# First depthwise taps on ScalarE, a gate of fewer steps, and a projection that begins with the lower rows

## The diff under test

- The first of the nine taps of each half map, a multiplication without an addition, is made by ScalarE (new step `tap`). VectorE makes the other eight.
- The gate's first layer is split: the contributions of all sums but the last are added by `se1a`, the last by `se1`. The bias of the second layer is now a row of its weights, tanh reads the bank directly, the factor 0.5 is folded into `w_proj`, and (1 + tanh) x w_proj is made chunk by chunk, each with its own signal to TensorE.
- The projection, and what follows it up to the store of a half of the tiles, begins with the lower half (`turned`); the first tap of `conv0_1` waits for three projections and no longer for six.
- Every place in TIMES is new, and so is the order on each engine.

```diff
+    def turned(t):
+        return (t + NTH) % NT
...
-        elif name == "se2":
-            pe.wait_ge(sem["se_vector"], at(3 * i + 1))
+        elif name == "se2":
+            pe.wait_ge(sem["se_scalar"], at(2 * i + 2))
...
+                late = N_S2 - 1
+                if name == "se1a":
+                    pe.wait_ge(sem["activated2"], at(N_S2 * a + late))
+                    pe.wait_ge(sem["t_activated2"], at(N_TC * (a + 1)))
+                    pe.wait_ge(sem["se_scalar"], at(2 * a - 1))
+                    for j, k in enumerate(chunk_of):
+                        if j != late:
+                            mm(SE1P, SE1[:, k, :], SUMS[:, j:j + 1], start=(j == 0), stop=False)
+                else:
+                    pe.wait_ge(sem["activated2"], at(N_S2 * (a + 1)))
+                    mm(SE1P, SE1[:, chunk_of[late], :], SUMS[:, late:late + 1], start=False, stop=True)\
+                        .then_inc(sem["se_matmul"], 1)
...
-                    last = mm(ring[bank][:, k:k + 1], SE2[:, 128 * k:128 * k + 128], S1, start=True, stop=True)
+                    last = columns(ring[bank][:, k:k + 1], SE2[:, 128 * k:128 * k + 128], S1)
...
-                if arg[0] == 0:
-                    pe.wait_ge(sem["se_vector"], at(3 * (a + 1)))
                 wait_bank(pe, prev)
                 for k in range(NCH + 1):
-                    weights = WPS[:, k if k < NCH else NCH + h, :]
-                    maps = conv(k, h) if k < NCH else ACC4
+                    if r == 0 and (h == 0 or k == NCH):
+                        pe.wait_ge(sem["se_vector"], at((NCK + 1) * a + (k + 1 if h == 0 else NCK + 1)))
+                    weights = WPS[:, k if k < NCH else NCH + 1 - h, :]
+                    maps = conv(k, 1 - h) if k < NCH else ACC4
...
+            elif name == "tap":
+                k, h = arg
+                m = n if k == 0 else a
+                src = mid_rows((k + (k == 0) + parity) % 2, HALF * h, HALF, c=0)
+                act.wait_ge(sem["activated1"], at(expanded_tiles(m, k, NT - 1 if h else NTH)))
+                if k <= 1:
+                    act.wait_ge(sem["projected"], at(NPR * (m - 1) + NTH - 1 if h else NPR * m))
+                f(rows(conv(k, h)), src, ACT.Identity, scale=WDW[:, k, 0:1]).then_inc(sem[f"tapped{h}"], 1)
...
-            elif name == "se3":
-                act.wait_ge(sem["se_vector"], at(3 * a + 1))
-                f(GATE[:, 1, :], GATE[:, 0, :], ACT.Tanh, scale=0.5).then_inc(sem["se_scalar"], 1)
+            elif name == "se2":
+                act.wait_ge(sem["se_matmul"], at(2 * a + 2))
+                act.wait_ge(sem["se_vector"], at((NCK + 1) * a))
+                f(GATE[:, :], ring[bank][:, 0:NCK], ACT.Tanh, scale=0.5).then_inc(sem["se_scalar"], 1)
...
                 if j == 0:
                     dve.wait_ge(sem["activated1"], at(expanded_tiles(m, k, NT - 1 if h else NTH)))
-                    if k <= 1:
-                        dve.wait_ge(sem["projected"], at(NPR * m))
-                    v.tensor_scalar(acc, src, WDW[:, k, j:j + 1], None, ALU.mult).then_inc(convolved, 1)
+                    dve.wait_ge(sem[f"tapped{h}"], at(tapped(m, k, h)))
...
-            elif name == "se2":
-                dve.wait_ge(sem["se_matmul"], at(2 * a + 2))
-                v.tensor_tensor(GATE[:, 0, :], ring[bank][:, 0:NCK], BSE2[:, :], ALU.add).then_inc(sem["se_vector"], 1)
             elif name == "se3":
                 dve.wait_ge(sem["se_scalar"], at(2 * a + 2))
-                v.tensor_scalar(GATE[:, 2, :], GATE[:, 1, :], 0.5, 0.5, ALU.mult, ALU.add)\
-                    .then_inc(sem["se_vector"], 1)
-                dve.wait_ge(sem["se_vector"], at(3 * a + 2))
                 dve.wait_ge(sem["projected"], at(NPR * a))
-                v.tensor_tensor(WPS[:, 0:NCK, :], WP[:, 0:NCK, :],
-                                GATE[:, 2, :].unsqueeze(2).to_broadcast([128, NCK, C]), ALU.mult)
-                v.tensor_scalar(WPS[CW:128, NCK, :], WP[CW:128, NCK, :], GATE[CW:128, 2, NCH:NCK], None, ALU.mult)\
-                    .then_inc(sem["se_vector"], 1)
+                for k in (*range(NCH), NCK, NCH):
+                    p0, p1, g = (CW, 128, NCH) if k == NCK else (0, CW, k) if k == NCH else (0, 128, k)
+                    v.scalar_tensor_tensor(out=WPS[p0:p1, k, :], in0=WP[p0:p1, k, :], scalar=GATE[p0:p1, g:g + 1],
+                                           in1=WP[p0:p1, k, :], op0=ALU.mult, op1=ALU.add).then_inc(sem["se_vector"], 1)
```

Of the new places, those of VectorE after the gate (a later one is a later turn; the tap numbers `dw` belong to the next image, the rest to this one, whose places have 10000 more):

```diff
-        "dw 0 1": (8759, 9328, 9453, 9691, 9806, 9869, 9928, 9984, 10404),
-        "x1": (18335, 18383, 18462, 18673, 18745, 19096), "rstd 0": (19837,),
+        "dw 0 1": (8659, 8670, 8672, 8814, 8881, 8968, 9219, 9220),
+        "x1": (18453, 18490, 18545, 18756, 18793, 18878), "rstd 0": (19076,),
+        "tap 0 1": (8634,), "tap 1 0": (9651,), "tap 1 1": (10939,), "tap 2 0": (13115,), "tap 2 1": (13844,),
```

More of the change, by code:

```diff
@@ L53 @@
     "SP": {
[L54 to L64, removed]
+        "load_x": (-535, 1745, 2268, 2940, 3238, 3978, 4064, 4252),
@@ new lines @@
+        "reload_x": (4379, 4748, 4860, 6938, 8913, 10149, 10502, 11916), "rstd_a": (5167,),
+        "fetch_a": (5472, 5630, 6137, 6547, 6709, 6794, 6939, 6991),
+        "save_s": (7459, 7709, 7882, 8057, 9449, 10988, 11808, 12436), "texp 0": (7587, 8424, 8763, 9560),
+        "texp 1": (10503, 10677, 10874, 10942), "texp 2": (11052, 11790, 11997, 12262),
+        "texp 3": (13187, 13646, 14264, 14285), "fetch_s": (17395, 18286, 18353, 18507, 19027, 19546, 19810, 19923),
+        "rstd 0": (19941,), "fetch 0": (19947, 20118, 20176, 20338, 20349, 20573, 20898, 21021), "rstd 1": (22358,),
@@ L65 @@
+        "fetch 1": (22503, 22601, 22639, 22810, 22908, 23116, 23357, 23454),
+        "shift": (24393, 24530, 24778, 25051, 25356, 25979, 26393, 26646), "rstd 2": (31022,),
+        "fetch 2": (31041, 31112, 31684, 31731, 33765, 33856, 34114, 34187),
+        "store": (34614, 34718, 35066, 37663, 37802, 37824, 39036, 39744),
     },
     "PE": {
-        "center_a": (3466, 3575, 3867, 4035, 4303, 4675, 4868, 5475),
-        "var_a": (3868, 4065, 4181, 4394, 4693, 5097, 5498, 5634), "expand 0": (6989, 7101, 7265, 7340, 7637),
[13 rows of a table removed]
@@ L82 @@
-        "combo": (25092, 25596, 25941, 26038, 26318, 26358, 26612, 26928),
[6 rows of a table removed]
+        "center_a": (3749, 3758, 3997, 4280, 4436, 4899, 5315, 5706),
+        "var_a": (3996, 4067, 4359, 5011, 5074, 5699, 5864, 5966), "expand 0": (6542, 6842, 7443, 7568, 7662),
[13 rows of a table added]
+        "combo": (25595, 25904, 26098, 26226, 26239, 26298, 26351, 26446),
[6 rows of a table added]
     },
     "ACT": {
-        "center_a": (3892, 4083, 4235, 4352, 4679, 5278, 5343, 5422), "expand 0": (7246, 7598, 7756, 8227, 8285),
[12 rows of a table removed]
-        "combo": (25404, 25572, 25812, 26104, 26326, 26601, 26964, 27229),
@@ L105 @@
-        "fold": (25770, 25833, 26182, 26730, 26957, 27074, 27161, 27457),
[4 rows of a table removed]
+        "tap 0 1": (8634,), "tap 1 0": (9651,), "tap 1 1": (10939,), "tap 2 0": (13115,), "tap 2 1": (13844,),
+        "center_a": (3856, 3948, 4091, 4218, 4516, 5156, 5397, 6015), "expand 0": (7648, 7925, 8060, 8219, 8364),
[12 rows of a table added]
+        "combo": (25487, 26171, 26358, 26377, 26400, 27118, 27346, 27578),
+        "fold": (26191, 26353, 26399, 27057, 27232, 27406, 27462, 27667),
[4 rows of a table added]
     },
     "DVE": {
-        "rstd_a": (5168,), "norm_a": (5622, 5814, 5991, 6773, 6831, 7212, 7671, 7960),
[13 rows of a table removed]
@@ L126 @@
-        "gn_var 1": (27487,), "gn_affine 1": (27751,), "gn_weights": (27774,),
[4 rows of a table removed]
+        "rstd_a": (5425,), "norm_a": (5843, 6212, 6673, 6881, 7178, 7308, 7658, 7768),
[13 rows of a table added]
+        "gn_var 1": (27816,), "gn_affine 1": (27831,), "gn_weights": (27854,),
[4 rows of a table added]
     },
     "POOL": {
-        "norm_a": (2245, 2298, 3298, 4019, 4530, 5386, 5455, 10126), "gn 0": (20768,), "root 0": (21305,),
-        "root 1": (23562,),
+        "norm_a": (1755, 3808, 3924, 4431, 5371, 7476, 7755, 7891), "gn 0": (19582,), "root 0": (18525,),
@@ L135 @@
+        "root 1": (24103,),
     },
@@ L138 @@
 LEAD = {
-    1: ("load_x", "reload_x", "center_a", "var_a", "rstd_a", "fetch_a", "norm_a", "save_s", "expand 0", "expand 1", "dw 0 1"),
-    0: ("expand 2", "dw 1 0", "dw 1 1", "dw 2 0", "dw 2 1", "silu2 0", "silu2 1", "silu2 2", "texp 0", "texp 1",
-        "texp 2", "texp 3", "tconv 0", "tconv 1", "tconv 2", "tconv 3", "se1", "se2", "se3", "fetch_s", "proj", "x1", "center 0", "var 0",
+    1: ("load_x", "reload_x", "center_a", "var_a", "rstd_a", "fetch_a", "norm_a", "save_s", "expand 0", "expand 1", "tap 0 1", "dw 0 1"),
+    0: ("expand 2", "tap 1 0", "tap 1 1", "tap 2 0", "tap 2 1", "dw 1 0", "dw 1 1", "dw 2 0", "dw 2 1", "silu2 0", "silu2 1", "silu2 2", "texp 0", "texp 1",
```

(122 more changed lines are left out.)

## The program it belongs to

```python
def conv0(x):                                   # MID = 576, SEH = 24
    h = silu(bn1(einsum('nchw,oc->nohw', x, w_exp)))
    h = silu(bn2(depthwise3x3(h, w_dw)))
    s = silu(h.mean(axis=(2, 3)) @ w_se1.T + b_se1)
    s = sigmoid(s @ w_se2.T + b_se2)            # the gate, one factor for each channel
    return bn3(einsum('nchw,oc->nohw', h * s[:, :, None, None], w_proj)) + x

def conv1(x):
    x = gelu(group_norm(conv1x1(x, w1, b1)))
    out = sum(gelu(conv1x1(shift_k(x), w_k, b_k)) for k in range(4))
    return conv1x1(group_norm(out), w3, b3)

def ffn(t):                                     # hidden = 384
    return qlinear(relu(qlinear(layernorm(t), W1, b1)), W2, b2)

for conv, f in ((conv0, ffn0), (conv1, ffn1)):
    x = x + conv(layernorm_over_channels(x))
    x = x + f(x)
```

## Where the time went without the edit

| | before |
|---|---|
| median of three | 5888.1 us |
| profiled execution: its time, its span | 5895.56 us, 5893.7 us |
| busy: PE, DVE, ACT, POOL | 5303.1, 4892.0, 4145.5, 574.4 us |
| mean granted TensorE clock | 0.945 |
| tap of VectorE with addition (L965), 1280 of them | 1.843 us each |
| projection matmuls (L596 and L679 reading w_proj_gated) | 652.7 + 665.7 us |
| TensorE's wait for DMA of `shifted` | 115.7 us in all |

### Its profile

The page is one execution under the profiler, slowest core; times in us unless marked ns, Lnnn a source line. Parts: engine busy times, 40 slices in busy tenths (PEclk is TensorE's granted clock), DMA queues, the critical chain, the costliest instruction groups (busy, mean ns, idle before and its releaser), DMA issues.

```text
span 5893.7 us, 165528 instructions
## 1 busy us (share of the span) xinstructions
PE 5303.1 (90%) x67266; PEld 2773.9 (47%) x67266; DVE 4892.0 (83%) x8119; ACT 4145.5 (70%) x7517; POOL 574.4 (10%) x431
## 2 busy tenths in 40 slices
PE   1889999999999999999999999999999998999986
PEld 0344555444555444555444555444555444555442
DVE  4878988888988888988888988888988888988874
ACT  1467766677867677777767867767867777867766
POOL 1111001111001111001111001111001111001100
PEclk9999999999999999999999999999999999999997
DMA  1334434444433444443444434445443445443433
GB/s 51 84 100 122 105 99 103 116 116 125 105 100 101 115 115 122 105 102 102 117 115 126 102 101 104 118 111 126 102 102 102 116 114 125 104 101 100 113 79 78
DMA packets 467883, 625.04 MB, mean 106 GB/s; under 512 B 81218, under 2 KB 466691, under 8 KB 467035
## 3 DMA queue, kind: packets, MB, share of 16 engines
q1 hardware_dynamic: 467132, 614.44, 41.2%
HBM read 272.13 MB, written 78.68 MB: 60 GB/s over the span
## 4 chain that ended last, share of the span: by engine, by line
PE 51%; issue 24%; DVE 8%; ACT 6%; POOL 6%; DMA 3%; SPq 1%; POOLq 0%; ACTq 0%; DVEq 0%
PE bank L596 21%; PE bank L650 11%; PE b_banks L596 7%; POOL x_in L1110 6%; PE bank L637 4%; PE sums_b L603 3%; PE sums_a L603 2%; DVE conv L965 2%; DMA x_in<-in_x 2%; ACT hidden L879 2%; PE bank L679 1%; ACT hidden L886 1%; DVE bn_stats L1037 1%; PE bank L666 1%; PE bank L660 1%
## 5 line engine op out<-in xcount | busy, mean ns | idle before, releaser
L965 DVE SCALAR_TENSOR_TENSOR conv<-mid,w_dw,conv 128x1568 f32<-128x1568 f32 x1280 | 2339.8, 1843 | 3.6
L761 PE MATMUL b_banks<-shifted,w_combo 128*32 128x392 f32 x6144 | 639.8, 543 | 179.8 <-DMA shifted<-g 115.7
L596 PE MATMUL bank<-xc_a,w_exp 128*32 128x392 f32 x5376 | 714.8, 509 | 43.7 <-DVE xc_a L948 38.7
L1110 POOL TENSOR_TENSOR x_in<-x_in,xc_a 96x392 f32<-96x392 f32 x256 | 509.7, 2000 | 1731.4 <-DVE xc_a L948 1125.4
L679 PE MATMUL bank<-conv,w_proj_gated 128*32 128x392 f32 x1920 | 665.7, 503 | 0.0
L596 PE MATMUL bank<-conv,w_proj_gated 128*32 128x392 f32 x5760 | 652.7, 495 | 0.2 <-DVE w_proj_gated L979 0.2
L596 PE MATMUL bank<-x,centering 128*32 128x392 f32 x4608 | 646.3, 504 | 1.5 <-ACT sq_a L790 0.5
L650 PE MATMUL bank<-phases,w_toeplitz 128*32 128x392 f32 x6144 | 645.1, 494 | 0.8 <-ACT phases L823 0.7
L879 ACT ACTIVATE hidden<-b_banks 128x1176 f16<-128x1176 f32 x512 | 590.6, 1153 | 40.5 <-PE b_banks L596 36.9
L637 PE MATMUL bank<-xc_a,w_exp 128*32 128x448 f32 x4096 | 593.6, 545 | 15.8 <-ACT mid L816 15.4
L886 ACT ACTIVATE hidden<-hidden 128x1176 fp8e5<-128x1176 f16 x512 | 607.3, 1186 | 0.8 <-PE bank L596 0.7
(11 more groups left out here) (165 smaller groups left out, 9279.0 us busy)
## 6 DMA issues: line engine op xcount, KB each, us to landing
phases_on<-phases SPq DMA_DIRECT2D x1024, 101.5 KB, 2.4
shifted<-g SPq DMA_DIRECT2D x512, 149.6 KB, 2.7
x_in<-in_x SPq DMA_DIRECT2D x512, 147.0 KB, 2.7
shifted<-g SPq DMA_DIRECT2D x256, 199.5 KB, 3.0
r_a<-rstd_row_a SPq DMA_DIRECT2D x256, 147.0 KB, 3.2
x_plus_norm<-x_in SPq DMA_DIRECT2D x256, 147.0 KB, 2.6
r_b<-rstd_row_c SPq DMA_DIRECT2D x256, 147.0 KB, 2.9
r_b<-rstd_row_b SPq DMA_DIRECT2D x256, 147.0 KB, 2.8
```

What stands on the lines that cost most here:

```text
L596: last = mm(o[j:j + QUAD, :], weights[:, j:j + QUAD], x, start=start, stop=stop)
L761: last = mm(rows(PB[32 * u:32 * u + 32, m, 0:TW]), WC[:, u // 2, 32 * m:32 * m + 32], SH[t % 2][:, u, :].rearrange("p (h w) -> p h w", w=G ...
L965: v.scalar_tensor_tensor(out=acc, in0=src, scalar=WDW[:, k, j:j + 1], in1=acc, op0=ALU.mult, op1=ALU.add).then_inc(convolved, 1)
L1110: g.tensor_tensor(xl, xl, xc_tile(t), ALU.add).then_inc(sem["xplus_a"], 1)
```

## Measured

Run time went down by 4.0%.

The kernel takes 5657.24 us (5654.06 to 5658.3) against 5889.41 us for the kernel before in the same runs: a ratio of 0.9601, 95% interval 0.9584 to 0.9618, some 232 us less.

A forecast was written before the change was run, and what follows sets the result against it. The prediction took VectorE's loop of taps, gate and projection as the bound; a third of some 14 us a frame kept, 4.5 us x 32 frames = 144 us, gave 5745 us, between 5640 and 5850.

The forecast's parts named there:

- the share of the whole that would be kept: Whole frame: a third of some 14 us off VectorE's loop kept, 4.5 us x 32 frames = 144 us.
- the cap: Whole frame: gain limited by TensorE's 11.7 us of idle time and by ScalarE's 8.4 us of added passes.
- a frame as a loop: 174 us frame: VectorE's taps until the gate, then the projection, during which the next taps may not start.
- The early start: During the projection: taps start after three of six projections, four taps (7.4 us) using time VectorE wastes.
- The gate chain: Last activation to gated weights, 8.7 us: loses perhaps 3 us, partly hidden by conv3's matmuls.
- The first taps: VectorE's taps: five first taps of 1.028 us move to ScalarE, taking 5.1 us a frame off VectorE.
- the 14 us a frame: VectorE's loop: first taps 5.1 us, early taps 7.4 us and gate perhaps 3 us, put together at some 14.
- The other side: ScalarE's five long passes delay evictions freeing TensorE's banks: up to 106 us longer, 5994 us or so; slower 0.12.

## Afterwards

### Why the prediction was right, and which terms it mis-sized

The forecast was a faster kernel, 5745 us between 5640 and 5850; it took 5657 us, 232 us less than before where 144 had been forecast. The direction and the mechanism held, and the time lies in the range, 17 us from its fast end. The sizes did not hold: the gate, the share of the whole that would be kept, and the cap behind that share. The frame it read (the time of one image), 174 us, was a short one too: the mean was 176.16.

The main cause of the gain is that VectorE works during the projection, in an order built on this. The lower half of the rows is projected first, and four taps of the next image run under the last three projections: VectorE's work in the 28 us behind the gate rose from 12.3 to 19.1 us a frame. Without this early start the new kernel took 5924 us, 267 us more.

- **What bounds the kernel.** The prediction read a frame as a loop: VectorE's taps up to the gate, then a projection during which it idles. The trace and the runs bear this out. In the new kernel made to wait for all six projections again, with only the places of those taps changed, VectorE did 6.9 us less work a frame in the 28 us after the gate, its waits for the projection's results grew from 183.8 to 482.6 us, and the time was 267 us longer, slower than the kernel before.
- **The early start, put at 7.4 us of VectorE's time with a third of all terms kept.** Taking it out of the new kernel costs 8.3 us a frame. This price holds the bad places that the four taps then get: TensorE waited 176.6 us for an addition behind them, and 159.6 us when they were moved behind it. And the early start isn't a gain by itself. With the old order and only those taps moved forward the kernel took 5839 us, no better than the 5825 us without the move; VectorE waited 102.9 us and no longer 4.7 for the factors of the FFN's normalization. An order fitted to the other features without the early start was not tried, so its own share stays open.
- **The gate chain, put at "perhaps 3 us", partly hidden.** This term was too small. From the last sum to the first projection it fell from 9.9 to 2.7 us, averaged over 32 frames; the prediction read it in a frame where it took 8.6. Some 2.6 us of the fall are the form of the gate in the new order: with the long form put back, the chain took 5.3 us and the kernel 5774 us, 117 us more. The frame grew by 3.4 us, more than the chain, so nothing of it is hidden, and the mean clock fell from 0.968 to 0.956. The rest is order and clock: before, TensorE had nine matmuls of conv3 ahead of the second layer, and six more, eight of the expansion and six of a centering between it and the projection, and in 24 of 32 frames the second layer ran at half the clock; now conv3 comes behind the second layer.
- **The first taps, 5.1 us a frame taken from VectorE.** With these taps back on VectorE the kernel took 5710 us, so they are worth 53 us, 1.6 us a frame (170.08 against 168.47 us). ScalarE pays 1605 ns for each where VectorE paid 1028; the 1.69 us that the prediction took from ScalarE's activations of that size was close. The Trainium skill ("Trainium Architecture — The Big Picture", The five engines, in one table) calls ScalarE the wrong place for simple arithmetic, with VectorE up to about 3 times as fast per element; here the factor is 1.6, and the move pays all the same. TensorE's waits for ScalarE's evictions ahead of the FFN's first matmuls did grow from 36.6 to 128.5 us, but they stand at 130.2 us with the taps on VectorE too, and at 128.4 us in the old steps with the new places, so they belong to the order and not to the taps.
- **The cap: "TensorE has only 11.7 us of idle time", and the third that was kept.** The gain of 7.69 us a frame stayed under 11.7, but not in the way the cap was meant: 5.89 us of it came out of TensorE's busy time and only 1.80 out of its idle time. Taking the busy time as fixed is the step that failed. A mean clock of 0.945 over 5893.7 us is a shortfall of 324 us, one of 0.968 over 5655.8 us is 181 us; the difference, 143 us, is an estimate from above of what the clock gave back, as it counts idle time too; TensorE's busy time fell by 181 us, of which 48 us are the gate's second layer, where form and clock changed (64.4 to 16.3 us). The prediction had a row with the clock at 0.52 before it and left it out of the sum. A better clock is not enough, though: the new steps in the old order ran at 0.968 as well and gained only 73 us, as TensorE's idle time grew by 50.5 us there. The third itself was worked out from no row; 232 us is about half of the 14 us a frame, and that a third still fell into a range of 210 us is partly luck.
- **The other side: ScalarE's long passes ahead of small evictions, 5994 us.** No run showed it; the new steps in the old order took 5825 us.
- **What the order is worth.** By itself it loses: the old steps in the new order took 6139 us, 242 us more than before, with taps of map 0 that must stand behind the projection. The new steps in the old order gain 73 us. Together they gain 232. The prices found by taking one thing out of the new kernel (267, 117 and 53 us, 437 in all) therefore add up to more than the gain; here, an order fitted to three features was a bad one for two of them. How the 159 us between 73 and 232 are shared among the early start and the single places was not tried, and neither was GpSimd's new wait alone.

### What to carry to other kernels

Look for a stretch in which the engine that bounds the rest of the loop idles because its next work overwrites what is still read; split the reader in halves, let the first half free its buffers, and re-place what follows: here the time won in one stretch was waited away in the next when the order behind it stayed. Price a serial chain at that point by its ends in the timeline, over all repeats and not in one (8.6 us in one frame here, 9.9 on average), and count what stands between its links in the in-order queue. Don't cap a gain by the idle time of an engine whose granted clock falls in the same stretches: part of its busy time can go too. And don't count a better clock as time gained: here it rose from 0.945 to 0.968 both in the kernel that gained 232 us and in one that gained 73.

### What the runs showed of the hardware

- **TensorE's clock follows its idling.** The new kernel's frame still has a place where it falls. In windows of 8 us (the clock is the column behind POOL):

```profile
3030.01:3038.02 8.01, 8.01 (x113) 4.21 (x108) 7.41 (x16) 7.96 (x18) 0.00 (x0) 1.00 0.48 131
3038.02:3046.03 8.01, 4.27 (x75) 2.47 (x67) 7.42 (x19) 7.88 (x9) 0.97 (x4) 0.93 0.71 179
3046.03:3054.04 8.01, 6.44 (x81) 3.35 (x85) 7.94 (x14) 7.46 (x14) 0.00 (x0) 0.64 0.66 160
```

  TensorE was busy for 4.27 of 8 us, waiting for ScalarE, and the granted clock then fell to a mean of 0.64, that is, to 1.2 GHz for most of the next window. That the array runs at one of two rates, 1.2 or 2.4 GHz, by how busy it was is what the Trainium skill says ("TensorE: Matmul & The Clock Gate", What's actually happening); the trace agrees, as every clock record in it is at 0.5 or at 1.0. With the long gate the first projection matmul took 0.86 us at a granted clock of 0.50, and one 1.3 us later 0.61 at 0.82, against 0.52 at 1.00 in the new kernel.
- **Small matmuls: the count isn't the cost.** The gate's second layer was 10 matmuls of 24 x 128 weights in 1.27 us before, at a granted clock of 1.0, and 2.29 us at 0.5; as 40 of 32 x 32 it takes 0.50 us at 1.0, and 0.71 at 0.5.
- **A GpSimd add and VectorE's tiny steps get in each other's way.** Two VectorE multiplications of 96 x 1 elements took 539 and 519 ns on average before (median 158 and 157, longest 976 and 933) and 152 and 155 ns after; GpSimd now waits for them before its next addition of 96 x 392. Without that wait, in the new order, they took 530 and 155 ns; with it, in the old order, 156 and 155. So the first of them is short only where GpSimd waits. The first group before:

```profile
L1066 DVE TENSOR_TENSOR gn_small<-gn_small,v_l 96x1 f32<-96x1 f32 x64 | 34.5, 539 | 17.4 <-POOL gn_small L1104 15.2
```

  and after:

```profile
L1083 DVE TENSOR_TENSOR gn_small<-gn_small,v_l 96x1 f32<-96x1 f32 x64 | 9.7, 152 | 21.7 <-POOL gn_small L1121 21.7
```

  The Trainium skill ("SBUF — State Buffer", two separate sides) says that GpSimd shares a port pair with VectorE instructions that have two inputs from SBUF or run in a 2-port mode, and that the pair is held by one of them at a time, for a whole instruction; the trace agrees. Part of the time only moved: the scaling of conv3's weights, now first behind the chain, rose from 266 to 1073 ns. What this wait is worth to the whole kernel was not tried alone.
